# Routing of a mixture of experts moved into the stages ahead of it, and a new order of gathers and scatters

### What is the reference?

```python
x = x + attention_16_heads(_layernorm(x)) 
x = x + ffn(_layernorm(x))          # the experts, below
x = x + gau(_layernorm(x))
x = x + ffn(_layernorm(x))          # same weights
x = x + state_space(_layernorm(x))
...
def _L0_ffn_ref(x, Wr, W1, b1, W2, b2):
    K = 2; CAP_FACTOR = 1.25
    B, T, C = x.shape                       # 4, 1024, 128
    E = Wr.shape[1]                         # 8
    capacity = int(T / E * CAP_FACTOR)      # 160
    probs = jax.nn.softmax(x @ Wr, axis=-1)
    topk_probs, topk_experts = jax.lax.top_k(probs, K)
    ...
    pos_all = jnp.cumsum(onehot, axis=1) - onehot
    pos = jnp.take_along_axis(pos_all, e_flat[..., None], axis=-1)[..., 0]
    keep = pos < capacity
    ...
    buf = buf.at[e_flat, b_idx, pos_c].add(x_rep * keep[..., None].astype(x.dtype))
    h = jax.nn.relu(jnp.einsum('ebnc,ech->ebnh', buf, W1) + b1[:, None, None, :])
    y = jnp.einsum('ebnh,ehc->ebnc', h, W2) + b2[:, None, None, :]
    y_tok = y[e_flat, b_idx, pos_c]
    y_tok = y_tok * keep[..., None].astype(x.dtype) * p_flat[..., None]
    return y_tok.reshape(B, T, K, C).sum(axis=2)
```

### Which lines change?

The steps of routing become pieces that other stages call. Batches are numbered 0 to 3 in the first expert stage and 4 to 7 in the second. In attention, the batch whose result was just added is routed during the first three or four pairs of the next batch: VectorE runs pieces at fixed steps, TensorE gets three entries a batch in its bank ring (transposes, logits, positions), each with waits on its users, and GpSimd scatters 6, 5 and 5 tiles between its copies. The GAU does the same for batches 4 to 6 between its score steps; batch 6 is scattered at the start of the second expert stage. The last batch of each stage (3 and 7) is routed between the experts of the stage's first two batches, and GpSimd gathers the stage's first batch ahead of that batch's scatters. The first batch's gathered results are added beside the experts of the third batch, in two halves (e is 3 and 6). Two of three barriers with their clearing of semaphores go; each stage waits on the previous stage's x_new instead. The routing's small tiles and its transposed tokens move to a region of their own. ScalarE's share (two copies and one exp a batch) moves along.

```diff
+A_ROUTE_ENTRIES = {(1, 5): "rt", (1, 6): "logits", (2, 4): "pos"}
+A_ROUTE_PIECES = {(0, 6): (0, 1), (0, 7): (2,), (1, 3): (3,), (1, 4): (4,), (1, 6): (5,), (1, 7): (6,), (2, 3): (7, 8),
+                  (2, 4): (9,)}
...
+            if b >= 1 and (p % 8, i) in A_ROUTE_ENTRIES:
+                entries.append((A_ROUTE_ENTRIES[p % 8, i], b - 1))
...
+        elif kind == "rt":
+            pe.wait_ge(k.M["xnT"], 2 * p + 2)
+        elif kind == "logits":
+            pe.wait_ge(k.M["shifted"], p + 1)
+        elif kind == "pos":
+            pe.wait_ge(k.M["scatter_idx"], p + 1)
...
+            entry = A_ROUTE_ENTRIES.get((p % 8, i)) if p >= 8 else None
+            if entry is not None:
+                wait_slot(entry, p // 8 - 1)
+            if entry == "rt":
+                pe_route_tokens(nc, k, pe, k.M, p // 8 - 1)
+            if entry == "logits":
+                pe_route_logits(nc, k, pe, k.M, p // 8 - 1)
+            if entry == "pos":
+                pe_route_positions(nc, k, pe, k.M, p // 8 - 1)
...
+            if p >= 8 and (p % 8, i) == (1, 5):
+                act_route_tokens(nc, k, act, k.M, p // 8 - 1)
+            if p >= 8 and (p % 8, i) == (1, 7):
+                act_route_exp(nc, k, act, k.M, p // 8 - 1)
...
+            if p >= 8:
+                for piece in A_ROUTE_PIECES.get((p % 8, i), ()):
+                    dve_route_piece(nc, k, dve, ch, k.M, p // 8 - 1, piece)
...
+        if p >= 8 and p % 8 == 3:
+            pool_scatter(nc, k, pool, k.M, p // 8 - 1, range(6, 11))
         spread(p, 0)
+        if p >= 8 and p % 8 == 0:
+            pool_route_root(nc, k, pool, k.M, p // 8 - 1)
+        if p >= 8 and p % 8 == 2:
+            pool_scatter(nc, k, pool, k.M, p // 8 - 1, range(0, 6))
+        if p >= 8 and p % 8 == 3:
+            pool_scatter(nc, k, pool, k.M, p // 8 - 1, range(11, 16))
...
-def pe_moe(nc, k, pe, sm):
-    pe_route_tokens(nc, k, pe, sm, 0)
-    pe_route_logits(nc, k, pe, sm, 0)
-    for b in range(k.B):
-        if b + 1 < k.B:
-            pe_route_tokens(nc, k, pe, sm, b + 1)
-        pe_route_positions(nc, k, pe, sm, b)
-        if b + 1 < k.B:
-            pe_route_logits(nc, k, pe, sm, b + 1)
-    for b in range(k.B):
-        pe_experts(nc, k, pe, sm, b)
-
-
-def act_route(nc, k, act, sm, b):
-    if b >= 1:
-        act.wait_ge(sm["logits"], b)
+def pe_moe(nc, k, pe, sm, first):
+
+    def route_beside_first(e):
+        if e == 2:
+            pe_route_tokens(nc, k, pe, sm, first + 3)
+        if e == 4:
+            pe_route_logits(nc, k, pe, sm, first + 3)
+
+    def route_beside_second(e):
+        if e == 0:
+            pe_route_positions(nc, k, pe, sm, first + 3)
+
+    pe_experts(nc, k, pe, sm, first, route_beside_first)
+    pe_experts(nc, k, pe, sm, first + 1, route_beside_second)
+    pe_experts(nc, k, pe, sm, first + 2)
+    pe_experts(nc, k, pe, sm, first + 3)
...
+def dve_route_piece(nc, k, dve, ch, sm, n, piece):
+
+    if piece < 2:
+        dve_route_statistics(nc, k, dve, ch, sm, n, piece)
+    elif piece == 2:
+        dve_route_variance(nc, k, dve, ch, sm, n)
+    elif piece < 5:
+        dve_route_normalize(nc, k, dve, sm, n, piece - 3)
+    elif piece == 5:
+        dve_route_shift(nc, k, dve, ch, sm, n)
+    elif piece == 6:
+        dve_route_choose(nc, k, dve, ch, sm, n)
+    elif piece == 7:
+        dve_route_index(nc, k, dve, ch, sm, n)
+    elif piece == 8:
+        dve_route_count(nc, k, dve, ch, sm, n)
+    else:
+        dve_route_place(nc, k, dve, ch, sm, n)
...
+ROUTE_BESIDE = {0: (3,), 1: (4,), 4: (5,), 5: (6,), 6: (7,), 7: (8,)}
+
+
+def dve_moe(nc, k, dve, ch, sm, first, norm_piece):
+
+    def route(e):
+        for piece in ROUTE_BESIDE.get(e, ()):
+            dve_route_piece(nc, k, dve, ch, sm, first + 3, piece)
+
+    def place(e):
+        if e == 1:
+            dve_route_piece(nc, k, dve, ch, sm, first + 3, 9)
+
     def next_norm(e):
         for piece in NORM_BESIDE[e]:
             norm_piece(0, piece)
 
     def first_choice(e):
-        if e == 5:
-            dve_combine_choice(nc, k, dve, ch, sm, 0, 0)
-
-    for b in range(k.B - 1):
-        dve_experts(nc, k, dve, sm, b, first_choice if b == k.B - 2 else None)
-    dve_combine_choice(nc, k, dve, ch, sm, 0, 1)
-    dve_experts(nc, k, dve, sm, k.B - 1, next_norm)
-    dve_combine(nc, k, dve, ch, sm, 1)
-
-
-def pool_scatter(nc, k, pool, sm, b):
-    pool.wait_ge(sm["scatter_idx"], b + 1)
+        if e in (3, 6):
+            dve_combine_choice(nc, k, dve, ch, sm, first, e // 6)
+
+    for piece in range(3):
+        dve_route_piece(nc, k, dve, ch, sm, first + 3, piece)
+    dve_experts(nc, k, dve, sm, first, route)
+    dve_experts(nc, k, dve, sm, first + 1, place)
+    dve_experts(nc, k, dve, sm, first + 2, first_choice)
+    dve_experts(nc, k, dve, sm, first + 3, next_norm)
+    dve_combine(nc, k, dve, ch, sm, first + 1)
...
+def pool_moe(nc, k, pool, sm, first, next_sm):
+
     def next_roots(c, t):
         if (c, t) in ((0, 7), (1, 5)):
             pool_norm_root(nc, k, pool, next_sm, 0, c)
 
-    for b in range(k.B):
-        pool_gather(nc, k, pool, sm, b, next_roots if b == 1 else None)
-        if b == 0 and "pad" in next_sm:
-            pool.wait_ge(sm["scattered"][k.B - 1], 256)
-            nc.gpsimd.memset(k.XNTp[:, 0:3], 0.0).then_inc(next_sm["pad"], 1)
-
-
-def sp_rows(nc, k, sp, sm, b):
-    sp.wait_ge(sm["scattered"][b], 256)
-    if b >= 2:
-        sp.wait_ge(sm["rows_ps"], 3 * (b - 1))
-    sp.dma_start(k.slot_rows[:, b % 2], k.slots_in[b].rearrange("(s p) c -> p s c", p=P)).then_inc(sm["rows"][b], 16)
-
-
-def sp_results(nc, k, sp, sm, b):
-    sp.wait_ge(sm["yt_act"], 2 * b + 2)
-    sp.wait_ge(sm["yt_dve"], b + 1)
-    sp.dma_start(k.slots_out[b].rearrange("(s p) c -> p s c", p=P), k.y_rows[:, b % 2]).then_inc(sm["y_stored"][b], 16)
-
-
-def sp_moe(nc, k, sp, sm):
-    sp_rows(nc, k, sp, sm, 0)
-    for b in range(k.B):
-        if b + 1 < k.B:
-            sp_rows(nc, k, sp, sm, b + 1)
-        sp_results(nc, k, sp, sm, b)
+    def later_roots(c, t):
+        if "kern" in next_sm and (c, t) in ((0, 7), (1, 7)):
+            pool_norm_root(nc, k, pool, next_sm, 1, c)
+
+    if first == 4:
+        pool_scatter(nc, k, pool, sm, 6, range(0, 8))
+    pool_route_root(nc, k, pool, sm, first + 3)
+    if first == 4:
+        pool_scatter(nc, k, pool, sm, 6, range(8, 16))
+    pool_gather(nc, k, pool, sm, first)
+    pool_scatter(nc, k, pool, sm, first + 3, range(16))
+    if "pad" in next_sm:
+        nc.gpsimd.memset(k.XNTp[:, 0:3], 0.0).then_inc(next_sm["pad"], 1)
+    pool_gather(nc, k, pool, sm, first + 1, next_roots)
+    pool_gather(nc, k, pool, sm, first + 2)
+    pool_gather(nc, k, pool, sm, first + 3, later_roots)
...
+def g_entries(b):
+
+    entries = []
+    for u in range(16):
+        entries.append(("score", u))
+        if b >= 1 and u == 5:
+            entries += [("rt", 0), ("rt", 1)]
+        if b >= 1 and u == 7:
+            entries.append(("logits",))
+        if b >= 1 and u == 13:
+            entries.append(("pos",))
+    return entries
+
+
+def g_bank(b, entry):
+
+    return g_entries(b).index(entry) % 4
+
+
+G_ROUTE_PIECES = {0: (2,), 2: (3,), 3: (4,), 8: (5,), 9: (6,), 10: (7,), 11: (8,), 14: (9,)}
...
+            if j == 2 and b >= 1:
+                wait_entry(b, ("rt", 0))
+                wait_entry(b, ("rt", 1))
+                pe_route_tokens(nc, k, pe, moe, b + 3)
+            if j == 3 and b >= 1:
+                wait_entry(b, ("logits",))
+                pe_route_logits(nc, k, pe, moe, b + 3)
+            if j == 6 and b >= 1:
+                wait_entry(b, ("pos",))
+                pe_route_positions(nc, k, pe, moe, b + 3)
...
+            for piece in range(2):
+                dve_route_piece(nc, k, dve, ch, moe, b + 3, piece)
...
+                for piece in G_ROUTE_PIECES.get(u, ()):
+                    dve_route_piece(nc, k, dve, ch, moe, b + 3, piece)
...
+def pool_gau(nc, k, pool, sm, moe):
     for b in range(1, k.B):
-        for ln in range(2):
-            pool_norm_root(nc, k, pool, sm, b, ln)
+        if b >= 2:
+            pool_scatter(nc, k, pool, moe, b + 2, range(0, 8))
+        pool_route_root(nc, k, pool, moe, b + 3)
+        if b >= 2:
+            pool_scatter(nc, k, pool, moe, b + 2, range(8, 12))
+        if b + 1 < k.B:
+            pool_norm_root(nc, k, pool, sm, b + 1, 0)
+        if b >= 2:
+            pool_scatter(nc, k, pool, moe, b + 2, range(12, 16))
+        if b + 1 < k.B:
+            pool_norm_root(nc, k, pool, sm, b + 1, 1)
...
+            pool_moe(nc, k, pool, k.M, 0, k.G)
+            pool_gau(nc, k, pool, k.G, k.M)
+            pool_moe(nc, k, pool, k.M, 4, k.S)
+            make_late_constants()
+            pool_mamba(nc, k, pool, k.S)
             finish(0)
-            pool.wait_ge(k.zeroed, k.N_ZERO * 16)
-            pool_moe(nc, k, pool, k.M1, k.G)
-            pool_gau(nc, k, pool, k.G)
-            make_late_constants()
-            finish(1)
```

(143 more changed lines are left out.)

332 lines of the change are left out of this document (162 added, 170 removed).

### Where does the old version spend its time?

One profiled execution on the slowest core, in us unless ns is written; L12 is line 12 of the kernel. 1 busy time (PEld: TensorE's weight loads), 2 busy tenths in 40 slices (PEclk: granted clock), 3 DMA queues, 4 the chain that ended last, 5 costly groups with the idle time before them and its releaser, 6 DMA issues.

```text
span 3182.4 us, 54642 instructions
## 1 busy us (share of the span) xinstructions
PE 2650.7 (83%) x20224; PEld 1734.5 (55%) x20224; DVE 2035.4 (64%) x4696; ACT 1692.3 (53%) x3342; POOL 909.7 (29%) x995
## 2 busy tenths in 40 slices
PE   7999999999999982788982767787975978888878
PEld 4666666766676662654442645666764622322325
DVE  5665566566655643167763146999998877777745
ACT  4766677567756640231110227867864436666662
POOL 1000000000000006461006454777776212232221
PEclk9999999999999995899985887898988989999999
DMA  5000000000000001210001211121211540110000
GB/s 175 2 2 2 2 2 1 2 2 2 2 1 2 1 25 42 56 53 4 1 7 44 57 53 41 61 73 62 72 69 53 190 134 2 55 55 2 2 2 27
DMA packets 79944, 114.24 MB, mean 36 GB/s; under 512 B 10109, under 2 KB 48172, under 8 KB 79680
## 3 DMA queue, kind: packets, MB, share of 16 engines
q1 hardware_dynamic: 71488, 97.07, 9.3%
q0 software_dynamic: 8192, 13.67, 1.6%
HBM read 77.66 MB, written 35.78 MB: 36 GB/s over the span
## 4 chain that ended last, share of the span: by engine, by line
PE 24%; issue 16%; DVE 10%; POOL 9%; another core or an unknown queue 3%; ACT 1%; DMA 0%; POOLq 0%; DVEq 0%; SPq 0%; ACTq 0%
POOL arena L1893 6%; DVE Wqkv L2164 5%; PE ps L2040 4%; PE ps L1031 3%; PE ps L1196 3%; PE ps L2012 2%; PE ps L645 1%; PE ps L2001 1%; PE ps L1205 1%; PE ps L1022 1%; PE ps L2005 1%; PE ps L632 1%; POOL arena L869 1%; PE ps L2049 1%
## 5 line engine op out<-in xcount | busy, mean ns | idle before, releaser
L367 ACT ACTIVATE arena<-ps 128x512 f32<-128x512 f32 (+1 forms) x640 | 333.5, 548 | 351.2 <-PE ps L280 349.8
L473 DVE CUSTOM_DVE_ANT_0 arena<-ps,causal 128x512 f32<-128x512 f32 (+3 forms) x512 | 282.2, 589 | 302.7 <-PE ps L267 302.6
L380 ACT ACTIVATE arena<-arena 128x640 f32<-128x640 f32 (+7 forms) x512 | 394.2, 770 | 33.8 <-DVE arena L473 29.1
L2164 DVE TENSOR_REDUCE Wqkv<-ps 128x2 f32<-128x1024 f32 (+3 forms) x384 | 353.2, 953 | 86.5 <-PE ps L2005 81.2
L2120 ACT ACTIVATE arena<-ps 128x1024 f32<-128x1024 f32 (+3 forms) x384 | 302.2, 809 | 162.5 <-PE ps L2012 158.8
L1893 POOL TENSOR_TENSOR arena<-arena,W 128x1024 f32<-128x1024 f32 x128 | 332.5, 2617 | 137.0 <-DVE W L1847 137.0
L280 PE MATMUL ps<-ident,arena 128*128 128x128 f32 x2304 | 343.0, 281 | 33.4 <-ACT arena L380 31.4
L1602 PE MATMUL ps<-rope,arena 128*128 128x128 f32 x2048 | 287.9, 304 | 95.1 <-DVE W L1833 48.4
L548 POOL COPY arena<-arena 128x512 f32<-128x512 f32 x64 | 39.3, 614 | 1074.0 <-DVE arena L497 635.7
L1602 PEld LDWEIGHTS ps<-rope,arena 128*128 128x128 f32 x2048 | 273.3, 216 | 125.2 <-issue 68.4
L301 PE MATMUL ps<-arena,rope 128*64 128x128 f32 x4608 | 336.4, 281 | 0.0
(11 more groups left out here) (260 smaller groups left out, 4256.4 us busy)
## 6 DMA issues: line engine op xcount, KB each, us to landing
select<-c_rows SPq DMA_DIRECT2D x64, 512.0 KB, 3.6
arena<-q_dram SPq DMA_DIRECT2D x4, 2048.0 KB, 8.9
arena<-k_dram SPq DMA_DIRECT2D x4, 2048.0 KB, 14.3
q_dram<-arena SPq DMA_DIRECT2D x24, 256.0 KB, 3.8
k_dram<-arena SPq DMA_DIRECT2D x24, 256.0 KB, 3.9
arena<-slots_in SPq DMA_DIRECT2D x8, 640.0 KB
slots_out<-arena SPq DMA_DIRECT2D x8, 640.0 KB, 4.3
slots_in<-select SPq DMA_DIRECT2D x4, 640.0 KB, 6.1
```

What stands on the lines that cost most here:

```text
L367: nc.scalar.activation(k.probT[:, n % 2, b0 * P:(b0 + nb) * P], k.ps[:, 4 + m % 2, 0:nb * P], ACT.Copy)\
L380: nc.scalar.activation(k.prob[:, i % 2, h, 0:w], k.prob[:, i % 2, h, 0:w], ACT.Exp, bias=k.neg_max[:, i % 2, h:h + 1], scale=-1.0, accum_o ...
L473: ins = nc.vector.tensor_tensor_reduce(k.prob[:, i % 2, h, 512 * g:512 * g + w], k.ps[:, banks[h], 0:w], k.causal[:, first:first + w], 1.0 ...
L2164: nc.vector.tensor_reduce(k.least[:, g, a, i % 4, c, :], k.ps[:, 2 * (m % 3):2 * (m % 3) + 2, 0:search_width(i, c)], AX_X, ALU.min)\
```

### How fast was the old version?

| what | us |
|---|---|
| median of three runs | 3170.45 (3157.43, 3172.7, 3170.45) |
| profiled execution, its own time | 3184.15 |
| its span in the trace | 3182.4 |
| first attention with its start, until its last result is added | to about 1176 |
| routing ahead of the first experts | 1176 to 1269 |
| first experts, until the GAU's first products | 1269 to about 1402 |
| GAU | 1402 to 1652 |
| routing ahead of the second experts | 1652 to 1743 |
| second experts, with the last gathers | 1743 to about 1912 |

### Faster or slower?

Run time went down by 2.5%.

| | before | after |
|---|---|---|
| median, us | 3170.86 (3157.43 to 3172.7, 4 runs) | 3090.3 (3085.14 to 3092.15, 4 runs) |
| span of the profiled execution, us | 3182.4 | 3090.4 |

The ratio is 0.9752, 95% interval 0.9723 to 0.9781: the kernel is faster by 2.5%, 80.6 us between the medians. Forecast were 3040 us and 3000 to 3090 us. The direction was right; the median lies 0.3 us above the range, and the gain is 0.6 of the one forecast.

The account below looks back on a forecast made before the run. Attention and GAU were taken as bound by TensorE, the routing stretches by a chain of small VectorE steps, GpSimd roots and scatters. 3170 - 208 + 73 = 3035 us; predicted 3040 us, range 3000 to 3090 us.

Parts of the forecast that it names:

- 188 us: Both routing stretches ahead of the experts: 97.2 and 91.0 us, taken off the path, minus 188 us.
- near 73 us: Expert stages: the first batch's gathers and fourth batch's scatters end near 73 us after the start, when its rows are wanted.
- each stage gains 10 us: Expert stages: TensorE comes in warm and the clear barriers go, 10 us gained at each, minus 20 us.
- less 5 us for routing beside it: Expert stages: routing batch 3 beside the experts adds 5 us at each stage, 10 us.
- I count no wait there: Expert stages: no wait counted for gathers and scatters ending about when the fourth batch wants its rows.
- 7 us of TensorE's work: Attention: routing brings TensorE 7 us a batch, 21 us in all.
- 4 us of waits in its bank ring: Attention: new waits in TensorE's bank ring add an estimated 4 us a batch; with the routing work, plus 33 us.
- +30 us: GAU: routing beside it adds 10 us a batch, plus 30 us.
- VectorE was to pass TensorE there: GAU: VectorE, busy 50.0 of 59.0 us, gets 9.5 us of routing a batch and passes TensorE.
- The way to the other side: Each of 18 new TensorE entries stalls the ring about 9 us behind VectorE: about 3190 us; chance of slower 0.02.

### Why the direction was right and the gain smaller

**What made the kernel faster.** Ahead of each expert stage stood a stretch in which all four batches were routed and TensorE was mostly idle (28.4 of 97.2 us busy in the first of the two). The change moves batches 0 to 2 of each stage into the stage before and routes the last beside the experts. The stretches shrank from 93.3 and 91.2 us to 0.1 us each. That is the main cause of the outcome; these 184.5 us less 102.4 us of growth elsewhere, plus 10.0 us from the second experts to the end, are the 92.0 us by which the span fell. The prediction had 188 us for it, and this step was right.

**Where it failed first: the expert stages.** The prediction said that GpSimd's gathers of the first batch and scatters of the fourth would end near 73 us behind the experts' start, that this causes no wait, and that each stage gains 10 us from a TensorE that comes in at full clock and from the barriers that go, less 5 us for routing beside it: -10 us for both stages together. They did end after 74.9 us, and the fourth batch's rows were in time. But the stages grew by 6.4 and 18.7 us, a miss of 35 us. While GpSimd issued 16 gathers and 16 scatters in one run of 41 us, ScalarE and VectorE saw TensorE's products up to 18 us late, and the second batch of experts took 56.0 us where 34.0 had been. With these gathers made plain loads by SyncE and these scatters left out, that batch took 21.7 us, both stages lost 70 us together, and the kernel took 3017.3 us, 0.954 of the time before where the change itself has 0.975. The step that failed is "I count no wait there": I looked for a wait on data and took GpSimd's DMAs for work that costs only GpSimd. The trace of before had the sign: its first two batches of experts took 39.8 and 34.0 us, beside 16 scatters and 16 gathers, and the third, with 8 gathers beside it, 24.5. The windows of the second and the third in the trace of before (length, busy us of PE, PEld, DVE, ACT and POOL, granted clock, DMA share, GB/s):

```profile
1310.20:1344.20 34.00, 23.80 (x148) 22.71 (x148) 6.28 (x18) 9.93 (x27) 16.01 (x16) 0.85 0.28 70
1344.90:1369.40 24.50, 20.93 (x148) 19.58 (x148) 8.25 (x26) 9.80 (x27) 7.97 (x8) 1.00 0.29 76
```

**Second: attention.** The prediction had 7 us of TensorE's work and 4 us of waits in its bank ring for each of three batches, 33 us; the stage grew by 64.3 us, 19.7 to 23.1 us a batch. The work was sized too high: the 7 us were read from the routing stretch, at a granted clock of 0.54, and the transposes, logits and positions took 11.4 us for all three batches in attention, 3.8 us each. The waits in the bank ring were sized well: 1.1 to 1.9 us at each of a batch's three new entries, where TensorE waits for VectorE to release a bank, 4.8 us a batch. What failed is that no other wait was in the sum. About 5.6 us a batch were GpSimd's order: its root of 1.64 us (the inverse root of the variance, for the norm) waits for VectorE and stands ahead of the weight copies that TensorE's next projection needs. With the root moved behind the copies attention ended 16.7 us earlier; the kernel took 3076.1 us, a ratio of 0.972 whose interval overlaps the change's. About 6.5 us a batch were the scatters: issued one pair of heads later, they took their delay along. The miss is 31 us, 64.3 less 33.

**Where the errors went the other way.** The GAU was put at +30 us and grew by 13.0. The three batches that carry routing grew by 9.3, 9.3 and 4.6 us, near the 10 forecast for each, but not by the way forecast. VectorE was to pass TensorE there; its busy time did go up by the 9.4 us read from the routing stretch, to 59.4 us, but TensorE was busy for 62.0 of the 68.0 us and stayed the busier one. TensorE's own work grew by some 5 us and its waits by some 4, so that the size came out was in part luck. The first batch of the GAU, which carries none, fell from 69.0 to 58.8 us, and the traces show where: before, VectorE waited 9.61 us for a root that stood on GpSimd behind the last gathers, TensorE then stood idle for 6.35 us, and its granted clock over the batch was 0.90. The change also put this root between the gathers; there TensorE's longest gap in the batch is 2.4 us, and its granted clock is 1.00. No run tried this alone. In the changed kernel the root starts at 1404.89 us, between two gathers. The lines of before:

```profile
1436.35 1.68 POOL L958 TENSOR_TENSOR rstd<-var_eps,minus_half 128x8 f32<-128x8 f32 x1
1438.06 1.11 DVE L945 TENSOR_SCALAR XN<-X,mv,rstd 128x128 f32<-128x128 f32 x4 [9.61 <-issue]
1440.68 3.78 PE L1031 MATMUL ps<-arena 128*128 128x512 f32 x4 [6.35 <-DVE arena L1137]
```

Another 10.0 us fell away behind the second experts and were not forecast. They need no cause in the change: in the four variants of the changed kernel that were run, none of which touches that part, it took 1298.7 to 1311.8 us, against 1311.9 before and 1301.9 after. Together these are 27 us, which hid part of the misses of 35 and 31 us.

**The way to the other side** was a stall of some 9 us at each of 18 new TensorE entries (18 times 9 us on top of the sum of 3035 us gives 3197 us, where the prediction said about 3190). TensorE waited at most 1.9 us at any of them; the large waits stood elsewhere.

**The new order on GpSimd.** The prediction gave it no price. With the fourth batch routed in one go ahead of the experts, and scattered before the first batch's gathers, the kernel took 3088.5 us, 0.9756 of the time before against the change's 0.9752. The experts started 17 us later, but the indirect DMAs fell into two runs beside two batches, which then took 34.7 and 35.0 us and not 27.8 and 56.0. So routing the fourth batch beside the experts bought nearly nothing, and what it bought was lost to one long run of DMAs.

### What carries over to other kernels?

Price a long run of GpSimd's indirect DMAs as a stall of whatever short chain between TensorE and its readers runs beside it, and keep the runs short or put them beside work with slack: beside a batch of experts 8 gathers cost at most 3 us, 16 cost 13 us, and 32 DMAs in one piece 34 us, while a batch of the GAU took 67.9 us with 4 scatters beside it and with 16. When work moves onto an engine that is "free", list what stands behind it in that engine's queue; a root of 1.64 us ahead of a copy cost more than its own length in TensorE's wait and clock. And before a stretch is called free of waits, compare batches that do the same work in the trace of before: 39.8, 34.0 and 24.5 us told of this cost. The two GAU batches, in the trace of the changed kernel (columns as above):

```profile
1436.90:1504.80 67.90, 61.91 (x201) 31.56 (x200) 59.36 (x185) 15.16 (x15) 8.65 (x7) 0.97 0.01 4
1504.80:1572.70 67.90, 61.71 (x201) 31.41 (x200) 59.48 (x185) 15.16 (x15) 21.05 (x20) 0.97 0.03 10
```

### What did the runs show of the hardware?

- In the second batch of experts, beside 16 gathers and 16 scatters by GpSimd, TensorE's signals come late: 2.5 us behind the recorded end of products 8 us into the run, 18.4 us behind that of products 26 us into it, and on time once the run is over. With 16 plain loads of the same size by SyncE in place of the gathers, and no scatters, the effect was gone. Not every run of indirect DMAs costs time: two batches of the GAU took 67.9 us each, one with 4 scatters beside it and one with 16.
- The time is lost ahead of the signal and not behind it. The trace's record of semaphore updates has TensorE's signals for the three products at 1285.10, 1295.01 and 1318.84 us, and both readers start 0.02 to 0.03 us later. Whether the products themselves are late or only the signal that tells of them, and by what path GpSimd causes it, stays open. The Trainium skill's page "Perfetto Trace Analysis", section "Per-instruction lifecycle: what the profiler-reported window actually captures", says that the end shown for a matmul is computed from its size and a delay of SBUF, and that the signal goes out only when PSUM has acknowledged the writes. By that rule a product can stand as finished and still be missing to its readers; the trace agrees, with products recorded as over at 1300.4 us that both readers took at 1318.9 us.
- The same section says that the end shown for a DMA issued by GpSimd is the end of its descriptors and not of the data. The trace agrees: the record of the run's last scatter ends at 1315.70 us, the last packet of its queue at 1316.5 us.
- A wait costs twice when the clock falls. In the stalled batch the eight passes of a product took 1.25 us before the first stall and 2.34 us after it, with a mean granted clock of 0.66 over the batch, so at times at the lower of its two levels, 1.2 GHz; the projection behind the 2.78 us wait ran at a granted clock of 0.57 and took 3.47 us and, without the wait, at 1.00 and took 1.98 us.
